# Layernorm, attention and ternary MLP on one core: the projection's next-group work moved between slots and engines

### Which function is being tuned?

```python
def _layernorm(x, axis=-1, eps=1e-05):
    m = jnp.mean(x, axis=axis, keepdims=True)
    v = jnp.var(x, axis=axis, keepdims=True)
    return (x - m) / jnp.sqrt(v + eps)
...
    # ternary_quant, groups of 64 weights, bf16
    scale = jnp.clip(jnp.mean(jnp.abs(w_g), axis=-1, keepdims=True), 1e-08, None)
    q = jnp.clip(jnp.round(w_g / scale), -1, 1)
    w_hat = (q * scale).reshape(w.shape)
    return w + jax.lax.stop_gradient(w_hat - w)
...
    # attention: 16 heads of 32
    qkv = jnp.einsum('bsd,ed->bse', hidden_states, w_qkv) + b_qkv
    q = q * cos + _rotate_half(q) * sin
    k = k * cos + _rotate_half(k) * sin
    attn = causal softmax(q k^T / sqrt(hd)); out = attn @ v
...
    xn = _layernorm(x, axis=-1)
    x = x + attention(xn, w_qkv, b_qkv) + ffn(xn, w_gate_up, w_proj)
```

### Which lines change?

- The normalisation `(x - mean) * rstd` moves from VectorE to ScalarE, as `rstd * x + nmr` with `nmr = -mean * rstd` made on VectorE. Statistics, root and application stand one slot earlier or later than before: 5, 6, 7 (were 4, 5, 8).
- TensorE's first two transposes of the next group move from slot 11 to slot 9, the casts and subtractions that unload them (`x_high`, `x_low`) from the end of the group to slots 10 and 11.
- V is unloaded by ScalarE as a plain copy. Its bias is added by one more float32r matmul per V tile: ones times a 33-row tile with the high part of the bias in row 0 and the low part in row 32.
- VectorE's ternary work and ScalarE's widening of a chunk stand one slot later.
- V's part of the weights is loaded and split first, then Q's and K's in four pieces; TensorE starts V when V's part is there.

```diff
-    WQ_CHUNKS = KT * 3 * D // cols
...
     CHUNK_AT = {0: 0, 1: 1, 3: 2, 5: 3, 7: 4, 9: 5}
-    STATS_AT, ROOT_AT, APPLY_AT = 4, 5, 8
-    BIAS = (16 + 1) * DMA
-    assert WQ_CHUNKS <= 2 and QPG % 3 == 0 and sorted(CHUNK_AT.values()) == list(range(QPG))
+    STATS_AT, ROOT_AT, APPLY_AT, TURN_AT = 5, 6, 7, 9
+    BIAS = 16 * DMA
+    BROWS = 33
...
+        nmr = sb("nmr", [P, TPG], F32)
...
-        bv = sb("bv", [P, D], F32)
+        bv = sb("bv", [BROWS, D], F32)
+        bvr = sb("bvr", [BROWS, D], F32R)
+        bvh = sb("bvh", [BROWS, D], F32R)
+        ones_r = sb("ones_r", [BROWS, P], F32R)
...
             sp.dma_start(xg[0][:, :, :], x[0]).then_inc(x_loaded[0], DMA)
-            for c in range(WQ_CHUNKS):
-                sp.dma_start(wq[c][:, :], w_qkv[:, c * cols:(c + 1) * cols]).then_inc(wqkv_loaded[c], DMA)
-            sp.dma_start(bv[:, :], b_v.broadcast_to([P, D])).then_inc(bias_loaded, DMA)
+            w = w_qkv.rearrange("p (k n) -> p k n", k=KT)
+            sp.dma_start(v_drawn, w[:, :, 2 * D:3 * D]).then_inc(wv_loaded, DMA)
+            for k in range(KT):
+                sp.dma_start(drawn(k), w[:, k, 0:2 * D]).then_inc(wqk_loaded[k], DMA)
+            sp.dma_start(bv[:, :], b_v.broadcast_to([BROWS, D])).then_inc(bv_loaded, DMA)
+            sp.dma_start(cs[0][:, :, :], rope[0]).then_inc(cs_loaded[0], DMA)
...
-            sp.dma_start(cs[0][:, :, :], rope[0]).then_inc(cs_loaded[0], DMA)
-            sp.wait_ge(wqkv_split, WQ_CHUNKS)
+            sp.wait_ge(w_split, 2)
             sp.dma_start(wq[0][:, :], w_mlp[0]).then_inc(wq_loaded[0], DMA)
             for g in range(NG):
                 b = g % 2
                 if g + 1 < NG:
-                    if g >= 1:
-                        sp.wait_ge(wa_ready, QPG * g)
+                    sp.wait_ge(*((wa_ready, QPG * g) if g >= 1 else (w_split, KT + 1)))
...
                     own.later(dve.tensor_scalar(r4[:, :], r3[:, :], 0.5, None, ALU.mult))
+                elif step == 4:
+                    if g >= 1:
+                        dve.wait_ge(xn_ready, g)
+                    own.later(dve.reciprocal(rstd[:, :], r4[:, :]))
                 else:
-                    own.later(dve.reciprocal(rstd[:, :], r4[:, :]))
-
-            def norm_apply(g):
-
-                b = g % 2
-                own.wait()
-                for t in range(TPG):
-                    last = dve.tensor_scalar(xg[b][:, t, :], xg[b][:, t, :], mv[:, t, 0:1], rstd[:, t:t + 1],
-                                             ALU.subtract, ALU.mult)
-                last.then_inc(xn_ready, 1)
...
-            def v_bias(g, t):
-                dve.wait_ge(v_ready, TPG * g + t + 1)
-                if g >= 1:
-                    dve.wait_ge(v_stored[t], g * DMA)
-                dve.tensor_tensor(vt[t][:, :], pj[(SLOTS * g + t) % PJ][:, :], bv[:, :], ALU.add).then_inc(v_read, 1)
...
-                if s - 1 not in CHUNK_AT:
+                if s - 2 not in CHUNK_AT:
                     return
-                k = CHUNK_AT[s - 1]
+                k = CHUNK_AT[s - 2]
...
-            for step in range(5):
+            for step in range(6):
                 norm_root(0, step)
-            norm_apply(0)
-            for c in range(WQ_CHUNKS):
-                dve.wait_ge(wqkv_hi, c + 1)
-                for k, part in itertools.product(range(KC * c, KC * (c + 1)), range(3)):
-                    last = dve.tensor_tensor(kept(w_lo, k, part), drawn(k, part), kept(w_hi, k, part).bitcast(F32),
-                                             ALU.subtract)
-                last.then_inc(wqkv_split, 1)
-            dve.wait_ge(bias_loaded, BIAS)
+            dve.wait_ge(w_hi_ready, 1)
+            dve.tensor_tensor(w_lo[:, :, 2 * D:3 * D], v_drawn, w_hi[:, :, 2 * D:3 * D].bitcast(F32),
+                              ALU.subtract).then_inc(w_split, 1)
+            dve.wait_ge(bvr_set, 2)
+            dve.wait_ge(bvh_ready, 1)
+            dve.tensor_tensor(bvr[HD:BROWS, :], bv[HD:BROWS, :], bvh[HD:BROWS, :].bitcast(F32),
+                              ALU.subtract).then_inc(bvr_ready, 1)
             for t in range(2):
                 x_low(0, t)
+            for k in range(KT):
+                dve.wait_ge(w_hi_ready, k + 2)
+                for ab in range(2):
+                    last = dve.tensor_tensor(kept(w_lo, k, ab), halves(k, ab), kept(w_hi, k, ab).bitcast(F32),
+                                             ALU.subtract)
+                last.then_inc(w_split, 1)
+            dve.wait_ge(bias_loaded, BIAS)
             for g in range(NG):
...
-                    if 1 <= s <= TPG:
-                        v_bias(g, s - 1)
...
                     if s == APPLY_AT and more:
                         norm_root(g + 1, 2)
                     if s == APPLY_AT + 1 and more:
-                        norm_apply(g + 1)
-                if more:
-                    for t in range(2):
-                        x_low(g + 1, t)
+                        norm_root(g + 1, 5)
+                    if s in (TURN_AT + 1, TURN_AT + 2) and more:
+                        x_low(g + 1, s - TURN_AT - 1)
...
+            def norm_apply(g):
+
+                b = g % 2
+                act.wait_ge(rstd_ready, g + 1)
+                for t in range(TPG):
+                    last = act.activation(xg[b][:, t, :], xg[b][:, t, :], ACT.Identity, bias=nmr[:, t:t + 1],
+                                          scale=rstd[:, t:t + 1])
+                last.then_inc(xn_ready, 1)
+
+            def unload_v(g, t):
+
+                act.wait_ge(v_ready, TPG * g + t + 1)
+                if g >= 1:
+                    act.wait_ge(v_stored[t], g * DMA)
+                act.activation(vt[t][:, :], pj[(SLOTS * g + t) % PJ][:, :], ACT.Copy).then_inc(v_read, 1)
...
-            for c in range(WQ_CHUNKS):
-                act.wait_ge(wqkv_loaded[c], DMA)
-                for k, part in itertools.product(range(KC * c, KC * (c + 1)), range(3)):
-                    last = act.activation(kept(w_hi, k, part), drawn(k, part), ACT.Copy)
-                last.then_inc(wqkv_hi, 1)
+            act.wait_ge(wv_loaded, DMA)
+            act.activation(w_hi[:, :, 2 * D:3 * D], v_drawn, ACT.Copy).then_inc(w_hi_ready, 1)
+            norm_apply(0)
+            act.wait_ge(bv_loaded, DMA)
+            act.activation(bvh[:, :], bv[:, :], ACT.Copy).then_inc(bvh_ready, 1)
+            act.wait_ge(bvr_set, 2)
+            act.activation(bvr[0:1, :], bv[0:1, :], ACT.Copy).then_inc(bvr_ready, 1)
             for t in range(2):
                 x_high(0, t)
+            for k in range(KT):
+                act.wait_ge(wqk_loaded[k], DMA)
+                for ab in range(2):
+                    last = act.activation(kept(w_hi, k, ab), halves(k, ab), ACT.Copy)
+                last.then_inc(w_hi_ready, 1)
             for g in range(NG):
...
-                    if s - 3 in CHUNK_AT:
-                        widen(g, CHUNK_AT[s - 3])
+                    if 1 <= s <= TPG:
+                        unload_v(g, s - 1)
+                    if s == APPLY_AT + 2 and more:
+                        norm_apply(g + 1)
+                    if s == TURN_AT + 1 and more:
+                        if g >= 1:
+                            act.wait_ge(xn_stored[(g + 1) % 2], 2 * ((g + 1) // 2) * DMA)
+                        for t in range(2):
+                            x_high(g + 1, t)
+                    if s - 4 in CHUNK_AT:
+                        widen(g, CHUNK_AT[s - 4])
                 rows_hi(g, QKT - 2)
                 rows_hi(g, QKT - 1)
                 for k in range(QPG):
-                    if list(CHUNK_AT)[k] + 3 >= SLOTS:
+                    if list(CHUNK_AT)[k] + 4 >= SLOTS:
                         widen(g, k)
-                if more:
-                    if g >= 1:
-                        act.wait_ge(xn_stored[(g + 1) % 2], 2 * ((g + 1) // 2) * DMA)
-                    for t in range(2):
-                        x_high(g + 1, t)
+
+        @block.gpsimd
+        def _(pool):
+            pool.memset(bvr[:, :].bitcast(F32), 0.0).then_inc(bvr_set, 1)
+            pool.memset(ones_r[:, :].bitcast(F32), 1.0).then_inc(bvr_set, 1)
...
-            pe.wait_ge(wqkv_split, WQ_CHUNKS)
...
+                pe.matmul(out, ones_r[:, :], bvr[:, :], start=True, stop=False)
                 for k in range(KT):
                     wv = slice(2 * D, 3 * D)
-                    pe.matmul(out, x_hi[b][:, k, tok], w_hi[:, k, wv], start=(k == 0), stop=False)
+                    pe.matmul(out, x_hi[b][:, k, tok], w_hi[:, k, wv], start=False, stop=False)
...
             for t in range(2):
                 transposes(0, t)
+            pe.wait_ge(w_split, 1)
+            pe.wait_ge(bvr_ready, 2)
             for g in range(NG):
                 for s in range(SLOTS):
+                    if g == 0 and s == TPG:
+                        pe.wait_ge(w_split, KT + 1)
                     if s < TPG:
                         v_tile(g, s)
```

(43 more changed lines are left out.)

### Where does the old version spend its time?

How to read it: one execution, slowest core, us unless ns; L and a number is a source line. 1 busy time by engine, 2 the same in 40 slices (tenths; PEclk the granted TensorE clock), 3 DMA queues, 4 the chain that set the end, 5 groups by cost and what they waited for, 6 DMA issues and landing times.

```text
span 3350.5 us, 62440 instructions
## 1 busy us (share of the span) xinstructions
PE 3123.9 (93%) x24304; PEld 2199.7 (66%) x24304; DVE 2042.0 (61%) x4172; ACT 1707.3 (51%) x3438; POOL 1778.1 (53%) x1064
## 2 busy tenths in 40 slices
PE   5777769999999959999999999999999999999998
PEld 4655548888888846666666666666666666666665
DVE  6787853333333327666666666766666666666662
ACT  3434433333333305666666665666666665666665
POOL 0000002222222206777778688677777777786886
PEclk9888889999999968999999999999999999999999
DMA  5646554111111171124034044043142241240400
GB/s 191 237 188 231 198 233 145 47 48 49 47 48 49 35 111 18 23 36 58 13 47 58 2 58 52 8 58 39 21 58 29 30 58 20 39 58 2 58 8 8
DMA packets 249186, 227.19 MB, mean 68 GB/s; under 512 B 206176, under 2 KB 206176, under 8 KB 238176
## 3 DMA queue, kind: packets, MB, share of 16 engines
q1 hardware_dynamic: 248928, 223.65, 29.9%
HBM read 135.53 MB, written 88.08 MB: 67 GB/s over the span
## 4 chain that ended last, share of the span: by engine, by line
PE 55%; DVE 5%; ACT 2%; issue 1%; DMA 1%; SPq 0%; DVEq 0%
PE mx L995 15%; PE st L1019 15%; PE pv L1033 13%; DVE pmax L1192 4%; PE misc L1056 3%; PE misc L1062 2%; PE misc L1070 1%; PE misc L1006 1%; ACT p L1147 1%; PE misc L1052 1%; PE misc L1045 1%; PE st L1022 1%; PE mx L998 1%; DVE yh L1219 1%; PE misc L1079 1%
## 5 line engine op out<-in xcount | busy, mean ns | idle before, releaser
L1192 DVE TENSOR_REDUCE pmax<-mx 128x1 f32<-128x512 f32 (+3 forms) x2304 | 1355.9, 638 | 678.2 <-PE mx L995 544.2
L1147 ACT ACTIVATE p<-st 128x512 f32<-128x512 f32 (+3 forms) x2304 | 1142.5, 584 | 771.9 <-PE st L1019 609.3
L1253 POOL TENSOR_TENSOR acc<-acc,p 128x1024 f32<-128x1024 f32 x544 | 1293.7, 2378 | 71.7 <-POOL acc L1253 31.0
L995 PE MATMUL mx<-kst,qst 96*128 96x512 f32 (+3 forms) x2304 | 941.5, 413 | 53.2 <-DMA vh<-v_tokens 35.5
L1019 PE MATMUL st<-qst,kst 98*128 98x512 f32 (+3 forms) x2304 | 942.6, 411 | 8.7 <-ACT p L1147 7.0
L1019 PEld LDWEIGHTS st<-qst,kst 98*128 98x128 f32 x2304 | 437.2, 190 | 302.2 <-issue 184.4
L995 PEld LDWEIGHTS mx<-kst,qst 96*128 96x128 f32 x2304 | 442.5, 192 | 211.4 <-DVE pmax L1192 127.0
L1033 PE MATMUL pv<-p,vh 128*32 128x512 f32 x3584 | 439.6, 600 | 0.9 <-ACT p L1147 0.8
L720 PE MATMUL gu<-m_x_hi,wt 128*128 128x512 f32 x1024 | 399.5, 390 | 23.5 <-DMA wt<-w_ternary 23.5
L721 PE MATMUL gu<-m_x_lo,wt 128*128 128x512 f32 x1024 | 399.3, 390 | 0.0
L775 POOL COPY sqa<-sq 128x512 f32<-128x512 f32 x8 | 4.9, 612 | 733.0 <-ACT sq L761 733.0
(11 more groups left out here) (111 smaller groups left out, 3696.9 us busy)
## 6 DMA issues: line engine op xcount, KB each, us to landing
qst<-qk_split SPq DMA_DIRECT2D x96, 256.0 KB, 12.2
kst<-qk_split SPq DMA_DIRECT2D x96, 256.0 KB, 17.5
qk_split<-e_hi SPq DMA_DIRECT2D x64, 256.0 KB, 2.0
qk_split<-e_lo SPq DMA_DIRECT2D x64, 256.0 KB, 2.3
wq<-w_mlp SPq DMA_DIRECT2D x8, 1536.0 KB, 10.0
w_ternary<-wqo SPq DMA_DIRECT2D x8, 1536.0 KB, 6.8
wt<-w_ternary SPq DMA_DIRECT2D x7, 1536.0 KB, 23.8
m_x_hi<-xn_split SPq DMA_DIRECT2D x9, 1024.0 KB, 4.8
```

Of the source, the lines that this page charges most:

```text
L995: last = pe.matmul(mx[p % BANKS][:, 0:w], qst[b][0:ROWS, q], kst[b][0:ROWS, kc * G:kc * G + w], start=True, stop=kc < g)
L1147: act.activation(pt[n % RING][:, j, w], st[(TPG * n + j) % BANKS][:, w], ACT.Exp, scale=SCALE).then_inc(p_ready, 1)
L1192: dve.reduce_max(pmax[k % 2][:, t, kc:kc + 1], mx[p % BANKS][:, 0:w], axis=AX.X).then_inc(mx_read, 1)
L1253: own.step(pool.tensor_tensor(out, a, b, ALU.add))
```

### How fast was the old version?

| | us |
|---|---|
| median of 3 runs | 3356.03 |
| the profiled execution's own time | 3352.88 |
| its span | 3350.5 |
| PE busy in the span | 3123.9 (93%) |
| DVE busy | 2042.0 (61%) |
| ACT busy | 1707.3 (51%) |
| PE busy, 200 to 300 us (inside `project`) | 80.69 of 100 |
| DVE busy, 200 to 300 us | 80.03 of 100 |
| ACT busy, 200 to 300 us | 41.71 of 100 |
| granted TensorE clock, 200 to 300 us | 0.88 |
| granted TensorE clock, 500 to 600 us (inside `mlp`) | 1.00 |

### What happened to the run time?

Run time went up by 1.5%.

The kernel became slower: 3407.77 us median of 4 runs (3406.48 to 3408.51) against 3357.45 of 4 (3351.28 to 3360.32), ratio 1.0152 with a 95% interval of 1.0134 to 1.017. The profiled execution of after took 3408.51 us, its span is 3406.7 us.

A forecast was written before the change was run, and what follows sets the result against it. VectorE was taken to set the projection's pace; per group -3.7 - 1.9 + 7.8 + 1.5 - 0.6 = +3.1 us, seven groups +22, first V tiles about -5, net +17: 3372 us, range 3335 to 3392.

The forecast's parts named there:

- the two ends: Outside the seven group periods: first V tiles start some 8 us sooner, held by first MLP weights, about -5 us.
- the way from last rotation to first row tile falls by 3.7 us: V stretch of each group: V's first tile overlaps the last slot, so the way falls from 22.4 to about 18.7 us.
- hide in TensorE's idle time: V tiles of the projection: the four added bias matmuls a group were to cost no time.
- The wait: VectorE at row tile 5, slot 9: stands for four normalisations (about 2.3), transposes and row tile (5.5), 7.8 us, up to 9.
- The start: Kernel's first V tiles: start some 8 us sooner, but the first MLP weights hold them, so about -5 us.
- The wait for row tile 1: Row phase of each group: another 1.5 us of wait, since VectorE has less left over from V.
- the work that left VectorE's row phase: Row phase of each group: VectorE loses 0.6 + 1.9 us, gains 0.6 us of x_lo, 1.9 us saved.
- the old waits that went: Row tile behind the transposes in the old order: VectorE's wait there, 0.63 us, goes, counted as -0.6 us a group.
- The other side: Row tile 5: VectorE, itself further behind, waits less; savings of 5.6 us a group stand almost alone, about 3320 us; faster 0.18.

### Why was the prediction right in direction and wrong in size?

The prediction was 3372 us, range 3335 to 3392. The kernel took 3407.8, slower by 50 us instead of 15. A group of the projection was to take 3.1 us longer and took 6.4 longer; the two ends were to give back 5 us and cost 3.5.

**What was right, and is the main cause.** The transposes of the next x moved ahead of the very row tile (the one of slot 9) that VectorE wants right after it has made `rstd` and `nmr` in slot 8. TensorE works its list in order, so that row tile waits for ScalarE's normalisation and for the transposes, and VectorE, which sets the pace of this stage, waits 9.0 us a group (mean of seven), where the old order let it wait 1.7 us at most. With the transposes put back to slot 11 and all else left as changed, that wait vanished and the kernel took 3372.1 us, 35.7 less, although V's first tile then no longer overlapped the group's last slot and the way through V grew by 4.4 us a group. With them at slot 10 the wait was 3.7 us, and the kernel took 3383.8. In the old kernel, the new order by itself made a wait of 6.1 us, and 3367.3 us.

**The step that failed most: "the way from last rotation to first row tile falls by 3.7 us".** The prediction let V's first tile run before the group ends, so that this way gets shorter. Over the seven groups it fell by 1.1 us (20.2 to 19.1), which is 2.6 us a group less than forecast and 18 us in all. (The prediction's 22.4 us for the way before is one group's, and counts from the start of the last two rotations, which take 1.3 us. That group's way is 21.1 us from their end.) Two things were left out of that term.
- The prediction let the bias matmuls "hide in TensorE's idle time". Three of the four V tiles lie between ScalarE's casts of MLP weights, which release TensorE 2.8 us after the last rotation, and the first row tile. In that part TensorE has no idle time. With the clock at 1.00 it took 14.3 us from the release to the first row tile (289.06 to 303.39), against 12.5 in the old kernel with the new order alone (208.23 to 220.75): 0.6 us a V tile. With the bias matmuls left out of the changed kernel a period was 1.9 us shorter.
- The clock. V's first tile now ends early and TensorE then stands idle for 2.1 to 2.6 us until those casts are done. In group 2 (of 0 to 7) its granted clock behind that gap was 0.54, then 0.62, and release to row tile took 17.4 us (161.96 to 179.37), 3.1 more than in group 4, where the clock stayed at 1.00 behind a gap of the same 2.1 us. Five of the seven groups paid some or all of it. So the way is 17.1 us in the two best groups and 20.2 in the four worst. Without the bias matmuls the gap was 2.5 us, the clock behind it 0.57 in all seven groups, and the way 16.8 us, still 1.5 more than with the new order alone.

Releases of TensorE in groups 2 and 4 of the changed kernel, and in the old kernel with the new order alone:

```profile
161.96 0.39 PE L662 MATMUL qs<-wa,block 128*128 128x512 bf16 x1 [2.10 <-ACT wa L563]
...
289.06 0.39 PE L662 MATMUL qs<-wa,block 128*128 128x512 bf16 x1 [2.14 <-ACT wa L563]
```

```profile
208.23 0.39 PE L624 MATMUL qs<-wa,block 128*128 128x512 bf16 x1 [0.42 <-ACT wa L537]
```

Busy times by stretch in the changed kernel, behind the two releases (stretch, its length, busy us of PE, PEld, DVE, ACT and POOL, granted clock, share and GB/s of the DMA):

```profile
161.90:166.00 4.10, 4.04 (x9) 2.80 (x10) 0.89 (x2) 3.13 (x7) 0.00 (x0) 0.54 1.05 415
166.00:170.00 4.00, 3.85 (x12) 2.74 (x13) 0.00 (x0) 0.49 (x1) 0.00 (x0) 0.62 0.98 304
```

```profile
289.00:293.00 4.00, 3.94 (x17) 2.89 (x18) 0.89 (x2) 3.14 (x7) 0.00 (x0) 1.00 1.07 417
```

The new order alone, with no bias matmul, shows that the size of the saving was not the problem: there the way from last rotation to first row tile is 15.3 us, 4.9 less than before. The change earned it and gave most of it back: 1.8 us to the bias matmuls, and the other 2.0, on average, to the clock.

**The wait was mis-sized: 7.8 us, measured 9.0.** The figures are those of the group whose wait was 9.36 us. The four normalisations were priced as plain casts, 2.3 us; with scale and bias per partition they took 2.92, 798 ns each. The Trainium skill (ScalarE: Activation LUTs, section "What ACT_TABLE_LOAD costs") gives 186 ns + 0.833 ns an element and about 93 ns for each pointer operand, so an estimate of 799 ns for 512 elements with two of them. The trace agrees, with its 798. Transposes and row tile took 6.5 us (204.33 to 210.87) at a granted clock of 0.57, behind 8.0 us of idle time; the prediction took the old order's 5.5, at 0.71 behind 4.3 us. Over seven groups the wait cost 1.2 us a group more than forecast, 8 us in all.

**The start: -5 us, measured +2.5.** The prediction let V's first tiles start some 8 us sooner and be held by the first MLP weights. V's first tile did start 6.3 us sooner (23.08 against 29.42), but the second stood waiting for the first MLP weights until 33.97, and then ran with the bias matmuls. Without them the first row tile is at 48.05, as before (48.12). Loading V's weights first gained nothing there.

**Small terms.** The wait for row tile 1 was 1.2 us (1.5 was said), the work that left VectorE's row phase 1.45 (1.9), the old waits that went 1.2 (0.6). So the period, in the order wait at slot 9, wait for row tile 1, work, old waits, way through V: +9.0 + 1.2 - 1.45 - 1.2 - 1.1 = +6.4 us, times seven = 45 us, and 3.5 at the two ends (2.5 at the start, 1.0 behind the last group's first row tile).

**The other side.** That VectorE would be so late itself that it did not wait, and the time 3320, needed slack that slot 8 does not have: between the root's last step (201.15) and the want of the row tile of slot 9 (row tile 5) there is one instruction of 0.29 us.

**What stays open.** Why a gap of 2.1 us lowers the clock in one group and not in another was not tried, nor the changed kernel with V's bias added on VectorE again. With the bias matmul left out the median fell by 22.1 us, of which the projection shows 15.9; the attention stage, whose code is the same, took 2116 to 2126 us in the profiled executions of the six kernels, and why is not known.

### What carries over to other kernels?

When an engine's list is in order, look at what stands directly behind a moved instruction, and ask who wants that next and how soon: a producer put one slot ahead of the tile that the bottleneck wants is on the critical path with its whole chain. Offloading work from the bottleneck pays only where the bottleneck does not wait for the result; in front of a wait it turns work into a longer wait. And idle time of an engine averaged over a stage hides nothing: an added matmul is free only if the gap is where the matmul goes.

### What did the runs show of the hardware that was not expected?

- A float32r matmul over 33 rows between ones over 128 rows costs about 0.6 us at the full clock, where each full one steps by 0.23 us (three steps of 0.32, 0.42 and 0.34 us in place of two of 0.23). Its weight load starts with the matmul instead of ahead of it, and so does that of the next one (0.36 and 0.24 us of idle weight loader). The Trainium skill (TensorEngine Tiling (Array Packing), section "Tiling Modes", "Key Properties") says that changing the tiling mode, not only the tile, drains TensorE. That a matmul over 33 rows is such a change is a guess: the gaps would fit it, but no run here changed the row count alone, so this reason is not shown.
- After idle gaps of 2.5 and 2.1 us, with one V tile between them, the granted clock was 0.54 in one group and 1.00 in another. With gaps of 2.4 and 2.5 us (no bias matmuls) it was 0.57 in all seven groups; with 2.7 and 0.4 us (the new order alone) it was 1.00.
